# Two expert stages and a state-space stage turned into one stream of units by batch rows

**Profiler page.** One profiled execution on the slowest core, in us unless ns is written; L12 is line 12 of the kernel. 1 busy time (PEld: TensorE's weight loads), 2 busy tenths in 40 slices (PEclk: granted clock), 3 DMA queues, 4 the chain that ended last, 5 costly groups with the idle time before them and its releaser, 6 DMA issues. The chain is left out here.

```text
span 2517.5 us, 42106 instructions
## 1 busy us (share of the span) xinstructions
PE 2108.7 (84%) x15601; PEld 1291.9 (51%) x15601; DVE 1753.9 (70%) x4148; ACT 1204.8 (48%) x2008; POOL 562.2 (22%) x426
## 2 busy tenths in 40 slices
PE   3899999996899987899978888888873678888756
PEld 2677777776544444544446666666661511111344
DVE  5677777775555455554567777777778789999677
ACT  2555555551454431444433433333332379999633
POOL 2333333331200002000014343344432200000231
PEclk8999999998799996899989999999996889999978
DMA  1000000000065430265420000000000050100000
GB/s 60 11 12 12 11 12 8 12 12 24 12 152 122 121 84 1 54 144 124 122 63 22 9 21 21 12 21 21 21 0 0 5 184 17 34 18 17 20 1 18
DMA packets 75351, 102.82 MB, mean 41 GB/s; under 512 B 27836, under 2 KB 54260, under 8 KB 69236
## 3 DMA queue, kind: packets, MB, share of 16 engines
q1 hardware_dynamic: 65971, 100.35, 15.1%
q10 hardware_dynamic: 9216, 0.27, 0.2%
HBM read 90.10 MB, written 10.49 MB: 40 GB/s over the span
## 5 line engine op out<-in xcount | busy, mean ns | idle before, releaser
L2473 DVE TENSOR_REDUCE qc_mx<-ps 128x1 f32<-128x1024 f32 x256 | 298.9, 1217 | 17.6 <-PE ps L2489 17.5
L2448 ACT ACTIVATE qc_E<-ps,qc_mx 128x1024 f32<-128x1024 f32 x256 | 284.7, 1114 | 28.0 <-DVE qc_mx L2473 27.9
L1186 DVE TENSOR_TENSOR moe_sg<-moe_sg,moe_us 128x512 f32<-128x512 f32 x192 | 132.2, 692 | 223.6 <-ACT moe_us L1283 223.6
L1279 ACT ACTIVATE moe_sg<-ps 128x512 f32<-128x512 f32 x192 | 114.7, 597 | 192.5 <-PE ps L1235 192.2
L2489 PE MATMUL ps<-qa_qs,qa_ks 64*128 64x512 bf16 x512 | 155.7, 392 | 54.4 <-ACT qc_E L2448 45.0
L1235 PE MATMUL ps<-moe_zT,moe_w 128*128 128x512 f32 x384 | 199.8, 602 | 0.0
L1238 PE MATMUL ps<-moe_zT,moe_w 128*128 128x512 f32 x384 | 198.0, 597 | 0.0
L1245 PE MATMUL ps<-moe_sg,moe_w 128*128 128x512 f32 x384 | 192.2, 592 | 0.0
L2498 PE MATMUL ps<-qc_E,qc_vz 128*32 128x512 f32 x1024 | 140.6, 623 | 5.7 <-DVE qc_vz L2467 2.9
L2489 PEld LDWEIGHTS ps<-qa_qs,qa_ks 64*128 64x128 bf16 x512 | 28.1, 95 | 227.0 <-ACT qc_E L2448 211.4
L1283 ACT ACTIVATE moe_us<-ps 128x512 f32<-128x512 f32 x192 | 114.7, 597 | 53.0 <-PE ps L1238 53.0
(11 more groups left out here) (417 smaller groups left out, 4539.2 us busy)
## 6 DMA issues: line engine op xcount, KB each, us to landing
moe_cb<-moe_rows SPq DMA_DIRECT2D x30, 768.0 KB, 5.8
moe_cb<-moe_rows SPq DMA_DIRECT2D x32, 512.0 KB, 6.3
moe_cb<-moe_rows SPq DMA_DIRECT2D x30, 256.0 KB, 5.8
moe_w<-in_moe_w SPq DMA_DIRECT2D x48, 128.0 KB, 2.1
gdn_Ab<-gdn_blocks SPq DMA_DIRECT2D x16, 256.0 KB, 3.2
la_W<-in_la_W SPq DMA_DIRECT2D x16, 256.0 KB, 2.8
qa_qs<-qk_rows SPq DMA_DIRECT2D x8, 512.0 KB, 4.0
qa_ks<-qk_rows SPq DMA_DIRECT2D x8, 512.0 KB, 5.0
```

The lines of the kernel that those rows point to most:

```text
L1186: e.tensor_tensor(sg[:, r, :], sg[:, r, :], us[:, r, :], ALU.mult).then_inc(s["au"], 1)
L2448: e.activation(E[:, t % 3, h, :], slot(u), ACT.Exp, bias=mx[:, u % 8:u % 8 + 1], accum_out=zs[:, u % 8:u % 8 + 1]).then_inc(s["drained"], 1)
L2473: e.tensor_reduce(mx[:, u % 8:u % 8 + 1], slot(u), AX, ALU.max, negate=True).then_inc(s["mx"], 1)
```

**Starting point.**

- median of 3 runs: 2520.49 us (2519.71 to 2520.86)
- the profiled execution: 2519.32 us
- its span: 2517.5 us
- busy in the span: TensorE 84%, VectorE 70%, ScalarE 48%, GpSimd 22%
- mean granted clock of TensorE: 0.926

**Task.**

```python
x = x + L0_attn_a(layernorm(x), ...)
x = x + L0_ffn(layernorm(x), ...)        # experts, first time
x = x + L0_attn_b(layernorm(x), ...)     # state space
x = x + L0_ffn(layernorm(x), ...)        # experts again, same weights
x = x + L1_attn_a(layernorm(x), ...)     # and three blocks more

def L0_ffn(x):                           # E = 32 experts, top 4, I = 96
    scores = sigmoid(x @ gate_w.T)
    topk_ids = top_k(scores + e_bias, 4)
    combine = the chosen scores, divided by their sum, zero elsewhere
    a = silu(einsum('th,ehi->tei', x, w1)) * einsum('th,ehi->tei', x, w3) * combine[:, :, None]
    return einsum('tei,eih->th', a, w2)

def L0_attn_b(x):
    u = rmsnorm(x) * ssm_norm_w
    h_t = lam * h_(t-1) + u_t @ B_w.T    # 32 states, one scan along the tokens of each batch row
    x = x + h @ C_w.T + D_skip * u
    z = rmsnorm(x) * ffn_norm_w
    return x + (silu(z @ w1.T) * (z @ w3.T)) @ w2.T      # 344 hidden
```

**Patch.** One function takes the place of the three stages. It runs four halves: batch row 0 and row 1 of the first expert stage, then row 0 and row 1 of the second. A half has 24 chunks over two groups, 48 units, so the stream has 192 units as before; expert weights are loaded once for each half. The units go on from one half to the next without a barrier. After its products or matmuls of a unit every engine runs `side(h, i)`, which holds the other work by the unit's number: the sums of the half before are turned and added (units 6 to 8), the state-space stage of the row that has just left the first expert stage is done within the units of the other row (units 9 to 33 of the second and third half), and the norm and routing of the next half come at units 31 to 43. The distance from matmuls up to matmul down is 12 units at first and 8 from the second half on, that from the first product to the second 8 and then 4. Two banks sum, banks 6 and 7 serve all the other work; four applications of a norm's factor in the state-space part move from VectorE to ScalarE. In the diff `turn`, `logits`, `turn_weights`, `turn_inputs`, `states`, `mix` and `turn_hidden` do on TensorE what the lines before did, for one half or one group, and the schedule of ScalarE follows the same numbers.

```diff
-LAG = 3 * NG
-AHEAD = 2 * NG
-NU_MOE = NHC * NG
+FS = 344
+FSC = [(0, 128), (128, 128), (256, 88)]
+NGB = NG // B
+UNITS = NHC * NGB
+HALVES = 2 * B
+RING = 16
...
+    cb = sb("cb", [P, 3, T])
...
+    sg, us = sb("sg", [P, RING, 512]), sb("us", [P, RING, 512])
...
+    def tail(m):
+        return 12 if m < 36 else max(8, 12 - (m - 35) // 3)
+    def ahead(m):
+        return 8 if m < 36 else max(4, 8 - (m - 35) // 2)
+    def groups(h):
+        return [(h % B) * NGB + j for j in range(NGB)]
...
+            def load_up(q):
+                if q >= 4:
+                    e.wait_ge(s["u"], NGB * (q - 3))
+                e.dma_start(w13[:, q % 4, :], c.dram["moe_w13"][q % NHC]).then_inc(s[f"w13_{q % 4}"], 16)
+            def load_down(q):
+                if q >= 2:
+                    e.wait_ge(s["down"], NGB * (q - 1))
+                e.dma_start(w2[:, q % 2, :], c.dram["moe_w2"][q % NHC]).then_inc(s[f"w2_{q % 2}"], 16)
+            def spread(q):
+                h = q // NHC
+                if q % NHC == 0:
+                    e.wait_ge(s["cT"], NGB * (h + 1))
+                    e.dma_start(rows[h], cT[:, :]).then_inc(s["rows"], 16)
+                    e.wait_ge(s["rows"], 16 * (h + 1))
+                if q >= 3:
+                    e.wait_ge(s["a"], NGB * (q - 2))
+                for x, r, n in chunk_rows(q % NHC):
+                    e.dma_start(cb[r:r + n, q % 3, :], rows[h, x, :].partition_broadcast(n)).then_inc(s[f"cb{q % 3}"], 16)
+            last = HALVES * NHC
...
+            for q in range(last):
+                if q + 4 < last:
+                    load_up(q + 4)
+                if q + 1 < last:
+                    spread(q + 1)
+                if q >= 4:
+                    load_down(q - 2)
...
+            def expert_sum(h):
+                for j, g in enumerate(groups(h)):
+                    e.wait_ge(s["yturn"], NGB * h + j + 1)
+                    e.tensor_tensor(grp(c.x, g), grp(c.x, g), bank4(c, 6 + j), ALU.add).then_inc(s["y"], 1)
...
+            def side(h, i):
+                if h >= 1 and i == 8:
+                    expert_sum(h - 1)
+                if h in (1, 2):
+                    g0, g1 = groups(h - 1)
+                    if i == 9:
+                        e.wait_ge(s["y"], NGB * h)
+                        ln_stats(c, e, lnS, g0)
+                    if i == 10:
+                        ln_stats(c, e, lnS, g1)
+                    if i == 11:
+                        ln_apply(c, e, lnS, g0)
+                    if i == 12:
+                        ln_apply(c, e, lnS, g1)
+                    if i == 17:
+                        e.wait_ge(s["lam"], 1)
+                        scan(g0)
+                    if i == 18:
+                        scan(g1)
+                    if i == 20:
+                        mixed(g0)
+                    if i == 21:
+                        mixed(g1)
+                    if i in (26, 27, 28):
+                        gated(g0, i - 26)
+                    if i == 29:
+                        ssm_sum(g0)
+                    if i in (30, 31, 32):
+                        gated(g1, i - 30)
+                    if i == 33:
+                        ssm_sum(g1)
+                if h + 1 < HALVES:
+                    if i == 31:
+                        normal_stats(h + 1, 0)
+                    if i == 33:
+                        ln_apply(c, e, ln, groups(h + 1)[0], (h + 1) // B)
+                    if i == 34:
+                        normal_stats(h + 1, 1)
+                    if i == 36:
+                        ln_apply(c, e, ln, groups(h + 1)[1], (h + 1) // B)
+                    if i == 39:
+                        route_a(h + 1)
+                    if i == 40:
+                        route_b(h + 1)
+                    if i == 41:
+                        route_c(h + 1)
...
+            done = 0
+            for m in range(HALVES * UNITS):
                 product(m)
-                if m >= AHEAD:
-                    weight(m - AHEAD)
-            for m in range(NU_MOE - AHEAD, NU_MOE):
-                weight(m)
-            for g in range(NG):
-                e.wait_ge(s["yturn"], g + 1)
-                e.tensor_tensor(grp(c.x, g), grp(c.x, g), bank4(c, g), ALU.add).then_inc(s["y"], 1)
+                while done <= m - ahead(m):
+                    weight(done)
+                    done += 1
+                side(m // UNITS, m % UNITS)
+            while done < HALVES * UNITS:
+                weight(done)
+                done += 1
+            expert_sum(HALVES - 1)
...
             def up(m):
-                k, g = m // NG, m % NG
+                h, q = m // UNITS, m // NGB
+                g = groups(h)[m % NGB]
                 z = zT[:, g * 512:(g + 1) * 512]
-                if g == 0:
-                    e.wait_ge(s[f"w13_{k % 4}"], 16 * (k // 4 + 1))
+                if m % UNITS == 0:
+                    e.wait_ge(s["taken"], NGB * (h + 1))
+                if m % NGB == 0:
+                    e.wait_ge(s[f"w13_{q % 4}"], 16 * (q // 4 + 1))
                 if m >= 2:
                     e.wait_ge(s["silu"], m - 1)
-                e.matmul(ps[:, 2 * m % 4, :], w13[:, k % 4, 0:P], z, start=True, stop=True).then_inc(s["g"], 1)
+                e.matmul(ps[:, 2 * m % 4, :], w13[:, q % 4, 0:P], z, start=True, stop=True).then_inc(s["g"], 1)
                 if m >= 2:
                     e.wait_ge(s["us"], m - 1)
-                e.matmul(ps[:, 2 * m % 4 + 1, :], w13[:, k % 4, P:2 * P], z, start=True, stop=True).then_inc(s["u"], 1)
+                e.matmul(ps[:, 2 * m % 4 + 1, :], w13[:, q % 4, P:2 * P], z, start=True, stop=True).then_inc(s["u"], 1)
             def down(m):
-                k, g = m // NG, m % NG
-                if g == 0:
-                    e.wait_ge(s[f"w2_{k % 2}"], 16 * (k // 2 + 1))
+                h, q, j = m // UNITS, m // NGB, m % NGB
+                k = q % NHC
+                if j == 0:
+                    e.wait_ge(s[f"w2_{q % 2}"], 16 * (q // 2 + 1))
+                if k == 0 and h:
+                    e.wait_ge(s["accT"], NGB * (h - 1) + j + 1)
                 e.wait_ge(s["a"], m + 1)
-                e.matmul(ps[:, 4 + g, :], w2[:, k % 2, :], sg[:, m % (4 * NG), :], start=(k == 0), stop=(k == NHC - 1),
+                e.matmul(ps[:, 4 + j, :], w2[:, q % 2, :], sg[:, m % RING, :], start=(k == 0), stop=(k == NHC - 1),
                          skip_group_check=True).then_inc(s["down"], 1)
-            for m in range(NU_MOE):
+            def turn_sums(h):
+                for j in range(NGB):
+                    e.wait_ge(s["accT"], NGB * h + j + 1)
+                    if h + 1 < HALVES:
+                        e.wait_ge(s["cT"], NGB * (h + 2))
+                    else:
+                        e.wait_ge(s["y"], NGB * h)
+                    transpose_cols(c, e, yT, 6 + j, GT * j).then_inc(s["yturn"], 1)
...
+            def gate_val(g, f):
+                m, (f0, fn) = NF * g + f, FSC[f]
+                j = g % NGB
+                if f == 0 and j == 0:
+                    e.wait_ge(s["fT"], g + 2)
+                elif f == 0:
+                    e.wait_ge(s["hid"], m)
+                else:
+                    e.wait_ge(s["fsilu"], m)
+                e.matmul(ps[0:fn, 6 + j, :], W1[:, f0:f0 + fn], local(fT, g), start=True, stop=True).then_inc(s["fgate"], 1)
+                if f:
+                    e.wait_ge(s["hid"], m)
+                elif j:
+                    e.wait_ge(s["out"], g)
+                e.matmul(ps[0:fn, 7 - j, :], W3[:, f0:f0 + fn], local(fT, g), start=True, stop=True).then_inc(s["fval"], 1)
+            def ssm_down(g):
+                e.wait_ge(s["hid"], NF * g + NF)
+                for t in range(GT):
+                    for f, (f0, fn) in enumerate(FSC):
+                        ins = e.matmul(ps[:, 6 + g % NGB, t * P:(t + 1) * P], hid[0:fn, g % NGB, f, t * P:(t + 1) * P],
+                                       W2[0:fn, f, :], start=(f == 0), stop=(f == NF - 1))
+                ins.then_inc(s["fdown"], 1)
+            def side(h, i):
+                if h == 0 and i == 4:
+                    turn_weights(0)
+                if h >= 1 and i == 8:
+                    turn_sums(h - 1)
+                if h in (1, 2):
+                    g0, g1 = groups(h - 1)
+                    if i == 15:
+                        turn_inputs(h, g0)
+                    if i == 16:
+                        turn_inputs(h, g1)
+                    if i == 17:
+                        if h == 1:
+                            e.wait_ge(s["sloaded"], 144)
+                        states(g0)
+                        states(g1)
+                    if i == 19:
+                        mix(g0)
+                    if i == 20:
+                        mix(g1)
+                    if i == 24:
+                        turn_hidden(g0)
+                    if i == 25:
+                        turn_hidden(g1)
```

(278 more changed lines are left out.)

333 lines of the change are left out of this document (66 added, 267 removed), and 3 rows, old and new, of the table s.

**Effect.** New time over old: 0.9829, so faster.

| | before | after |
|---|---|---|
| median | 2520.10 us (4 runs, 2518.81 to 2520.86) | 2476.93 us (4 runs, 2475.54 to 2477.97) |
| ratio | | 0.9829, 95% interval 0.9812 to 0.9846 |
| span of the profiled execution | 2517.5 us | 2475.0 us |
| mean granted clock of TensorE | 0.926 | 0.938 |

The kernel became 43 us faster, 1.7%.

A forecast was written before the change was run, and what follows sets the result against it. The prediction took TensorE as the limit in the expert units; 29.7 us of idle time, about 21 of clock and 4 of preface, in all 55, less 12 for handovers, gave 43 us gained: 2477 us, between 2466 and 2495.

The forecast's parts named there:

- TensorE is the limit in the units, the work stays the same: Expert-stage units: TensorE busy all the time at full clock; the change keeps all 192 units and every state-space matmul.
- 29.7 us of standing still go: Between the two expert streams: TensorE's idle time in five stretches from 930 us on, together 29.7 us, can go.
- Lower clock, 21 us: Stretches between the two streams, to 1060 us: busy time times clock missing to 1.00, about 21 us, an upper bound.
- The preface, 4 us: Before the first unit: the 16 us preface treats only half of the tokens, an estimated 4 us less.
- 47 handovers at 0.25 us, 12 us: Between TensorE's units: some 47 pieces of side work, each with an estimated 0.25 us handover, cost 12 us.
- The transfers add nothing: Transfers in the stream, at 118 GB/s: they gain only the expert weights loaded a second time; no cost counted.
- The sum: Whole kernel: 55 us of savings less 12 us of handovers, 43 us gained, 2477 us.

**Why the time came out as predicted, and which terms did not.**

**The main cause.** The state-space work left a stage of its own, in which TensorE waited 21.7 us for VectorE's norms and ran partly at half clock, and took places between the expert units, where TensorE was never idle for it. Left out, that work makes the kernel before 88.7 us faster and the changed kernel 53.0 us: laying it between the units is worth 35.7 of the 43 us. The other 7.6 us are one stream of four halves in place of two expert stages with a preface and an end each (2431.54 against 2423.96 us without the state-space work). Halves alone gain nothing: with the state-space stage put back between two streams of two halves the kernel took 2530.55 us, 10 more than before. That leaves the joining of the two expert stages, which no run shows by itself.

**TensorE is the limit in the units, the work stays the same.** Right: the prediction let only TensorE's time count; 192 units in both kernels, TensorE busy for 535.1 of 540 us after the change, VectorE for 305.8 and ScalarE for 257.7 with the side work on them.

**29.7 us of standing still go.** Right: the prediction counted 29.7 us between the two expert streams in which TensorE ran no matmul. By its waits it stood there for VectorE, 21.7 us for the norms of the state-space stage, 6.9 for the norm ahead of the second expert stage and 1.0 for the scan. In the stream none of these waits is left, and 5.1 us of idle time remain between 684 and 1250 us. The Trainium skill, "Perfetto Trace Analysis", section "Optimization Strategy", says that a kernel whose most-contended engine changes over time may gain from interleaving such regimes. The trace agrees: VectorE was busy for 13.56 of 15 us from 945 to 960 us before, TensorE for 4.04, and the interleaving was worth 35.7 us.

**Lower clock, 21 us.** Too large, and the first step that failed: the prediction took TensorE's busy time in the slow stretches times the missing clock, named it an upper bound and then put it into the sum whole. The matmuls that the trace before shows at half speed lose about 14 us start to start: 5 in the mix (the output matmuls of the state space), 2.5 in the gate (its gated MLP), 2.6 in the first units and 3.5 in the logits of the second expert stage. No run shows these 14 us as a whole. With filler matmuls in TensorE's idle time, and no work moved, the kernel gained 3.3 us, as the clock still fell in the mix and the logits; that run prices a part only. Rows of busy time do not show the loss: from 980 to 1000 us before TensorE is busy for 17.29 of 20 us at a clock of 0.60. The Trainium skill, "Perfetto Trace Analysis", section "Identifying the Most-Contended Engine", calls the busy share of matmuls a poor measure of the distance to the limit; the trace agrees, since the mix's pieces count as busy at 0.72 us from start to start as they do at 0.42.

**The preface, 4 us.** Near: the norm and routing ahead of the first unit treat half of the tokens; 15.5 us from the first issue to the first unit before, 10.6 after, so 5.0.

**47 handovers at 0.25 us, 12 us.** Wrong, the second step that failed: the prediction gave each piece of side work between two units a price beyond its matmuls. The 30 state-space pieces among them take 51.4 us of TensorE, and the kernel with them takes 53.0 us longer than without (49.4 by the length of the stream), so next to nothing is left for handovers. A matmul of the side work starts 0.86 us after that of the unit ahead of it, as the next unit's would. The chain over four engines has its steps some units apart, so each result was ready when TensorE came to it.

**The transfers add nothing.** Wrong in a small way: the prediction gave the second load of the expert weights no time. A chunk of expert weights serves two units instead of four, and the ninth unit waited 2.5 us for its weights behind the routing weights in the queue; later waits for weights and routing made it 5.0 us.

**The sum.** 29.7, about 14 and 5.0, less the 5.1 us of idle time left, give 43.6; the three stages became 45.9 us shorter, so some 2 us stay without a row of their own. The prediction's 55 less 12 came to the same figure in part by luck, because a clock term 7 us too large stood against a handover term 12 us too large and 5 us of waits left out.

**What to carry to other kernels.**

Where one stage saturates an engine and the next is a chain that leaves this engine waiting, work out what the chain costs as pure time of that engine (51 us here) and what it costs as a stage (88 us): the difference is an estimate of what laying one into the other can give (37 us here, 35.7 by the runs), if the data allow it (here a batch row apart) and if each step of the chain stands a unit or more behind the step that feeds it. Splitting the work into halves is the price of that, not a gain: with the state-space stage between two streams of two halves the kernel took 10 us more than before. Its first preface was 5 us shorter, but its first expert stage took 3.7 us longer: the trace shows 3.0 us of waiting for weights, a clock of 0.76 for 7 us about the end of that wait, and 2.6 us of TensorE for the second row's transposes and logits among the units. A clock deficit summed from busy time is a bound; the starts of the slow matmuls give a nearer estimate.

**What the runs showed of the hardware beyond that.**

In the kernel before with filler matmuls in TensorE's idle time the clock was 1.00 (2.4 GHz) from 945 to 960 us and still at the start of the mix, a chain of 32 small float32 matmuls. It fell 4 us into the mix and was 0.50 (1.2 GHz) from 974 to 989 us, where the records show TensorE busy for 15.00 of 15 us. Ahead of the mix, between the last filler at 962 us and 970, TensorE had stood still four times, for 2.7 us in all. In the kernel before, without fillers, the clock fell 6 us into the mix (1.00 from 966.0 to 971.7 us, 0.50 from 972 to 984). In the stream the mix stayed at 1.00; there it comes in four pieces of eight matmuls, each about 3 us long between 128x512 matmuls, and no run separates the two differences. The Trainium skill, "TensorE: Matmul & The Clock Gate", section "What's actually happening", has the clock held low by default and released by the engine's recent activity; the idle stretches before agree (0.50 from 945 to 960 us with 4.04 of 15 us busy), while in this chain busy time by the records did not keep it up.

The first block, which no kernel here changes, came in two variants. The kernel before and then the changed kernel from 75 to 90 us, same columns:

```profile
75.00:90.00 15.00, 14.54 (x271) 9.62 (x271) 9.79 (x11) 6.29 (x11) 10.30 (x6) 0.79 0.01 3
```

```profile
75.00:90.00 15.00, 14.53 (x233) 8.81 (x232) 5.81 (x7) 5.06 (x8) 9.81 (x6) 0.51 0.01 2
```

With the clock at 0.51 there, the second round of that block's transfers was issued at 93.95 us instead of 90.36. The profile of the kernel before without its state-space stage shows the slow variant too (0.52), that of the stream without it the quick one (0.82), so it comes with and without the change. There is one profile of each kernel, so whether it goes by the execution or by the program is not shown. It is the larger part (3.6 us) of the 5.1 us by which the stream began later in the profile after.
